# Gated recurrence with a ternary feed-forward on one core: one power of two for each weight matrix, and the opening rearranged

**Profiler page.** How to read it: one execution, slowest core, us unless ns; L and a number is a source line. 1 busy time by engine, 2 the same in 40 slices (tenths; PEclk the granted TensorE clock), 3 DMA queues, 4 the chain that set the end, 5 groups by cost and what they waited for, 6 DMA issues and landing times.

```text
span 1307.0 us, 27070 instructions
## 1 busy us (share of the span) xinstructions
PE 1248.8 (96%) x6660; PEld 633.1 (48%) x6781; DVE 1142.0 (87%) x2649; ACT 1043.4 (80%) x1846; POOL 1013.0 (78%) x2096
## 2 busy tenths in 40 slices
PE   3999999999999999999999999999999999999885
PEld 1454555555554545555454555545555554555442
DVE  6877898998989899898998989899998989998785
ACT  4656888888888888888888888888888888887786
POOL 2125888888888888888888888888888888888744
PEclk9999999999999999999999999999999999999998
DMA  7543364555655445465544645554555654434311
GB/s 223 149 98 82 80 133 119 110 133 119 142 120 131 116 107 137 117 138 124 129 109 114 138 118 133 129 127 104 118 139 121 133 129 92 105 85 94 64 45 65
DMA packets 363026, 152.66 MB, mean 117 GB/s; under 512 B 326684, under 2 KB 329128, under 8 KB 362920
## 3 DMA queue, kind: packets, MB, share of 16 engines
q1 hardware_dynamic: 361936, 150.27, 49.4%
q10 hardware_dynamic: 984, 1.38, 0.4%
HBM read 38.08 MB, written 33.55 MB: 55 GB/s over the span
## 4 chain that ended last, share of the span: by engine, by line
PE 84%; DVE 7%; issue 5%; DMA 1%; ACT 1%; POOL 1%; DVEq 0%; SPq 0%; POOLq 0%; ACTq 0%
PE bankG L1128 24%; PE bankZ L1128 23%; PE bankH L1128 22%; PE bankF L1159 7%; PE bankY L1173 4%; PE bankK L1215 2%; PE bankK L1214 2%; DVE h_scaled L1010 1%; DVE absmax L973 1%; DMA y<-in_W_zs 1%; DVE h_lo L921 1%; DVE x_split L1017 1%; DVE bankH L1003 1%; DVE bn_stats L938 0%; DMA qT<-q 0%
## 5 line engine op out<-in xcount | busy, mean ns | idle before, releaser
L1128 PE MATMUL bankZ<-xT,wz_hi 128*128 128x512 f16 x1024 | 306.1, 381 | 1.8 <-DMA xT<-tT 1.8
L1128 PE MATMUL bankH<-xT,wh_hi 128*128 128x512 f16 x1024 | 304.6, 379 | 0.0
L610 ACT ACTIVATE bankG<-bankG,raw_biases,inverse_scales 128x512 f32<-128x512 f32 x128 | 96.1, 751 | 132.2 <-PE bankG L1128 132.2
L1128 PE MATMUL bankG<-h_hi,wg_hi 128*128 128x512 f16 x512 | 194.2, 379 | 3.8 <-DVE h_lo L921 3.5
L1128 PE MATMUL bankZ<-xT,wz_lo 128*128 128x512 f16 x512 | 194.8, 380 | 0.0
L1128 PE MATMUL bankH<-xT,wh_lo 128*128 128x512 f16 x512 | 194.0, 379 | 0.0
L1128 PE MATMUL bankG<-h_lo,wg_hi 128*128 128x512 f16 x512 | 194.0, 379 | 0.0
L1128 PE MATMUL bankG<-h_hi,wg_lo 128*128 128x512 f16 x512 | 194.0, 379 | 0.0
L517 POOL TENSOR_SCALAR q<-q_plus_magic 128x512 bf16<-128x512 f32 x118 | 176.7, 1497 | 0.1
L1128 PEld LDWEIGHTS bankH<-xT,wh_hi 128*128 128x128 f16 x1024 | 100.1, 98 | 121.2 <-DVE h_scaled L1010 0.5
L1010 DVE TENSOR_TENSOR_SCAN h_scaled<-one_minus_z,h_scaled,bankH 128x512 f32<-128x512 f32 x120 | 152.4, 1270 | 0.6
(11 more groups left out here) (186 smaller groups left out, 2970.5 us busy)
## 6 DMA issues: line engine op xcount, KB each, us to landing
x_ring<-in_x SPq DMA_DIRECT2D x32, 1024.0 KB, 5.7
out_dram<-x_ring SPq DMA_DIRECT2D x128, 256.0 KB, 2.2
xT<-x_split SPq DMA_TRANSPOSE x124, 3.2
tT<-t_split SPq DMA_TRANSPOSE x118, 3.2
qT<-q SPq DMA_TRANSPOSE x118, 2.4
raw_g<-in_W_g SPq DMA_DIRECT2D x1, 1024.0 KB, 5.6
x_ring<-in_weight ACTq DMA_DIRECT2D x1, 1024.0 KB, 5.1
y<-in_W_zf SPq DMA_DIRECT2D x1, 512.0 KB, 9.9
```

Source lines behind the costliest of these rows:

```text
L610: nc.scalar.activation(pG[:, :], pG[:, :], ACT.Sigmoid, bias=raw_b[:, 2, b:b + 1], scale=inv[:, 2, b:b + 1]).then_inc(gate_ready, 1)
L1128: last = nc.tensor.matmul(ps[:, :], *operands[n], start=n == 0, stop=n == 3 * NB - 1)
```

**Starting point.**

- median of three runs: 1310.0 us
- the profiled execution, its own time: 1308.88 us
- its span in the trace: 1307.0 us
- TensorE busy (PE): 1248.8 us, 96%
- VectorE (DVE) / ScalarE (ACT) / GpSimd (POOL) busy: 1142.0 / 1043.4 / 1013.0 us
- share of PE in the chain that ended last: 84%

**Task.**

```python
xn = layernorm(x)
z  = sigmoid(xn @ [W_zf W_zs] + b_z)
ht = xn @ [W_hf W_hs] + b_h
h  = scan(h[t] = (1 - z[t]) * h[t-1] + z[t] * ht[t])     # along the 8192 steps
y  = sigmoid(h @ W_g + b_g) * h
x  = x + layernorm(y)
t  = layernorm(x) @ Hadamard(512)
q  = round_to_4_bits(t)                                   # one scale per row
x  = x + layernorm(q @ ternary(weight).T)
```

**Change tried.** Each matrix gets one power of two instead of one per column: the largest column norm is taken with a reduction to one value per partition. ScalarE applies it as the scale operand while it writes the high half, and VectorE multiplies by it in the instruction that forms the low half; the separate multiplications of the raw weights, the transposes that turned row scales into columns, and the scaling of W_g's rows are gone. The weights are requested from ScalarE's queue, x and the biases from SyncE's; the second x block is requested once W_z has landed, W_g once W_h has. The statistics of the first eight tiles are taken in groups of two, two and four. VectorE instead of GpSimd squares W_h. W_g is squared in the opening and its high half is written in slot 3 instead of slot 4. In slots 1 and 2 the x tiles 4 to 7 are handled before the z sigmoid (ScalarE) and before z times h (VectorE) instead of at the slot's end.

```diff
+OPENED = (slice(0, 2), slice(2, 4), slice(4, 8))
...
-            def halves(dst, first, second, done):
-                for n, w in enumerate((first, second)):
-                    sp.dma_start(dst[:, :, n * D // 2:(n + 1) * D // 2],
-                                 w.rearrange("(k p) n -> p k n", p=P)).then_inc(done, 16)
             def opening():
                 load(0, 0)
-                halves(raw_z, W_zf, W_zs, got_z)
-                halves(raw_h, W_hf, W_hs, got_h)
+                for n, b in enumerate((b_hf, b_hs)):
+                    sp.dma_start(b_row[:, n * D // 2:(n + 1) * D // 2],
+                                 b.rearrange("(a n) -> a n", a=1).broadcast_to([P, D // 2])).then_inc(got_brow, 16)
+                sp.wait_ge(consts, 1)
+                for n, b in enumerate((b_zf, b_zs, b_hf, b_hs)):
+                    sp.dma_start(b_blocks[2 * n:2 * n + 2, :], b.rearrange("(k p) -> k p", p=P)).then_inc(got_b, 16)
+                sp.dma_start(b_blocks[2 * NB:3 * NB, :], b_g.rearrange("(k p) -> k p", p=P)).then_inc(got_b, 16)
+                sp.wait_ge(got_z, 32)
                 load(0, 1)
+                sp.wait_ge(got_h, 32)
+                sp.dma_start(raw_g[:, :, :], W_g.rearrange("(k p) n -> p k n", p=P)).then_inc(got_g, 16)
                 for k in range(NB):
                     x_transposed(k, k)
-                sp.dma_start(raw_g[:, :, :], W_g.rearrange("(k p) n -> p k n", p=P)).then_inc(got_g, 16)
+                sp.dma_start(had_f, had).then_inc(got_had, 16)
...
@@ GpSimd
-            def opening():
-                first_rstds(0)
-                gp.wait_ge(got_h, 32)
-                for b in range(NB):
-                    gp.tensor_tensor(sq_h[:, b, :], raw_h[:, b, :], raw_h[:, b, :], ALU.mult).then_inc(squares_h, 1)
-                first_rstds(1)
-            opening()
+            for n in range(len(OPENED)):
+                first_rstds(n)
...
@@ ScalarE
+            def halves(dst, first, second, done):
+                for n, w in enumerate((first, second)):
+                    act.dma_start(dst[:, :, n * D // 2:(n + 1) * D // 2],
+                                  w.rearrange("(k p) n -> p k n", p=P)).then_inc(done, 16)
+            halves(raw_z, W_zf, W_zs, got_z)
             act.wait_ge(consts, 1)
             nc.scalar.activation(carrier[:, 3:4], magic[:, 0:1], ACT.Sigmoid)
-            for n, b in enumerate((b_zf, b_zs, b_hf, b_hs)):
-                act.dma_start(b_blocks[2 * n:2 * n + 2, :], b.rearrange("(k p) -> k p", p=P)).then_inc(got_b, 16)
-            act.dma_start(b_blocks[2 * NB:3 * NB, :], b_g.rearrange("(k p) -> k p", p=P)).then_inc(got_b, 16)
-            act.dma_start(had_f, had).then_inc(got_had, 16)
+            halves(raw_h, W_hf, W_hs, got_h)
             def hi_half(n, raw, hi):
+                act.wait_ge(scale_set, n + 1)
                 for b in range(NB):
-                    act.wait_ge(scaled, NB * n + b + 1)
-                    nc.scalar.activation(hi[:, b, :], raw[:, b, :], ACT.Copy).then_inc(w_hi_set, 1)
+                    nc.scalar.activation(hi[:, b, :], raw[:, b, :], ACT.Copy, scale=power[:, n:n + 1])\
+                        .then_inc(w_hi_set, 1)
...
-                    act.wait_ge(cols, 2)
-                    act.wait_ge(got_g, 16)
-                    for b in range(NB):
-                        nc.scalar.activation(sq_g[:, b, :], raw_g[:, b, :], ACT.Square, scale=g_rows[:, b:b + 1])\
-                            .then_inc(squares, 1)
-                if s == 4:
+                if s == 3:
                     hi_half(2, raw_g[:, :, :], wg_hi)
...
+                for k in first_tiles(s):
+                    norm_x(k, k, None, None)
+                    x_hi(k, k)
                 if active(s):
                     z_sigmoid(s, j % NB)
                 if active(s + QV):
...
-                for k in first_tiles(s):
-                    norm_x(k, k, None, None)
-                    x_hi(k, k)
...
                 hi_half(1, raw_h, wh_hi)
+                act.wait_ge(got_g, 16)
+                for b in range(NB):
+                    nc.scalar.activation(sq_g[:, b, :], raw_g[:, b, :], ACT.Square).then_inc(squares, 1)
...
@@ VectorE
-            def powers(n, row, square):
+            def largest(n, ps):
+                ve_.wait_ge(norms, n + 1)
+                link(v.tensor_reduce(peak[:, n:n + 1], ps[:, :], AX.X, ALU.max, apply_absolute_value=True))
+            def power_of_two(n):
                 top = (TOP, HTOP, TOP)[n]
-                row, square = row.bitcast(I32), square.bitcast(I32)
-                link(v.tensor_scalar(row, square, 1, 0x7F800000, ALU.logical_shift_right, ALU.bitwise_and))
-                v.tensor_scalar(row, row, -1.0, float((189 + top) << 23), ALU.mult, ALU.add)\
-                    .then_inc(scale_row, 1)
-            def scale_block(n, b, raw, row):
-                ve_.wait_ge(scale_row, n + 1)
-                v.tensor_tensor(raw[:, b, :], raw[:, b, :], row, ALU.mult).then_inc(scaled, 1)
+                scale, square = power[:, n:n + 1].bitcast(I32), peak[:, n:n + 1].bitcast(I32)
+                link(v.tensor_scalar(scale, square, 1, 0x7F800000, ALU.logical_shift_right, ALU.bitwise_and))
+                v.tensor_scalar(scale, scale, -1.0, float((189 + top) << 23), ALU.mult, ALU.add)\
+                    .then_inc(scale_set, 1)
             def lo_half(n, raw, hi, low):
                 for b in range(NB):
                     ve_.wait_ge(w_hi_set, NB * n + b + 1)
-                    last = v.tensor_tensor(low[:, b, :], raw[:, b, :], hi[:, b, :], ALU.subtract)
+                    last = v.scalar_tensor_tensor(low[:, b, :], raw[:, b, :], power[:, n:n + 1], hi[:, b, :],
+                                                  ALU.mult, ALU.subtract)
                 last.then_inc(weights, 1)
-            def column(ps):
-                return ps[:, :].rearrange("p (b t) -> p b t", b=NB)[:, :, 0]
...
+                group = OPENED[n]
+                for k in range(group.start, group.stop):
+                    first_stats(k)
+                ve_.wait_ge(stat_x, group.stop)
+                for k in range(group.start, group.stop):
                     last = v.bn_aggr(mv0[:, k, :], st0[:, k, :])
                 last.then_inc(mv_open, 1)
...
             def opening():
-                for k in range(NB):
-                    first_stats(k)
                 first_batch(0)
+                first_batch(1)
                 ve_.wait_ge(got_brow, 32)
-                link(v.scalar_tensor_tensor(b_row[:, :], b_row[:, :], 2.0, b_row[:, :], ALU.mult, ALU.mult))
-                link(v.tensor_scalar(b_row[:, :], b_row[:, :], TINY, None, ALU.max))
-                ve_.wait_ge(norms, 1)
-                powers(0, rows[:, 0, :], pZ[:, :])
+                link(v.tensor_reduce(peak[:, 3:4], b_row[:, :], AX.X, ALU.max, apply_absolute_value=True))
+                link(v.scalar_tensor_tensor(peak[:, 3:4], peak[:, 3:4], 2.0, peak[:, 3:4], ALU.mult, ALU.mult))
+                link(v.tensor_scalar(peak[:, 3:4], peak[:, 3:4], TINY, None, ALU.max))
+                largest(0, pZ)
+                power_of_two(0)
+                x_lo(0, 0)
+                ve_.wait_ge(got_h, 32)
                 for b in range(NB):
-                    if b % 2 == 0:
-                        x_lo(b // 2, b // 2)
-                    scale_block(0, b, raw_z, rows[:, 0, :])
+                    if b == 2:
+                        x_lo(1, 1)
+                    v.tensor_tensor(sq_h[:, b, :], raw_h[:, b, :], raw_h[:, b, :], ALU.mult).then_inc(squares_h, 1)
                 for k in (2, 3):
                     x_lo(k, k)
+                largest(1, pH)
+                link(v.scalar_tensor_tensor(peak[:, 1:2], peak[:, 1:2], 2.0 * D, peak[:, 3:4], ALU.mult, ALU.add))
+                power_of_two(1)
                 lo_half(0, raw_z, wz_hi, wz_lo)
-                ve_.wait_ge(norms, 2)
-                link(v.scalar_tensor_tensor(rows[:, 1, :], pH[:, :], 2.0 * D, b_row[:, :], ALU.mult, ALU.add))
-                powers(1, rows[:, 1, :], rows[:, 1, :])
-                for b in range(NB):
-                    scale_block(1, b, raw_h, rows[:, 1, :])
                 z_columns()
                 lo_half(1, raw_h, wh_hi, wh_lo)
                 h_columns()
-                for k in range(NB, OPEN):
-                    first_stats(k)
-                first_batch(1)
+                first_batch(2)
                 ve_.wait_ge(cols, 2)
             def ahead(s):
                 if s == 2:
-                    ve_.wait_ge(norms, 3)
-                    powers(2, rows[:, 0, :], pG[:, :])
+                    largest(2, pG)
+                    power_of_two(2)
                 if s == 3:
-                    ve_.wait_ge(scale_row, 3)
-                    for b in range(NB):
-                        v.scalar_tensor_tensor(raw_g[:, b, :], raw_g[:, b, :], g_rows[:, b:b + 1], rows[:, 0, :],
```

(104 more changed lines are left out.)

**Predicted.** TensorE was taken to bound the kernel from slot 5 on, so only the opening and slots 0 to 4 counted: 4.7 - 2.8 + 1.8 + 1.5 = 5.2 us saved, giving 1304.8 us, range 1301.2 to 1307.9.

**After the run.** New time over old: 1.023, so slower.

The changed kernel takes 1339.0 us (median of four runs, 1337.8 to 1342.0) against 1309.7 us for the kernel before: 1.023 times as long, 95% interval 1.0217 to 1.0243. It is 29 us slower; 1304.8 us was forecast. The profiled execution took 1337.8 us, its span is 1335.9 us.

What follows compares the result with a forecast made beforehand.

Steps and rivals of the forecast that it cites:

- The step that failed: Slot 5 on: TensorE binds, its matmuls unchanged, so only the opening and slots 0 to 4 move the end, savings arriving whole.
- The opening: Opening and slots 0 to 4: gains less new waits were to save 5.2 us in all.
- x and W_z asked for side by side: Opening: with the second x block held back, both x and W_z land by about 10 to 10.5 us.
- ScalarE begins the first x tile at 13.8 us: Opening: statistics in pairs let x tile 0 begin near 13.8 us, 2.0 us sooner than 15.79.
- the first z product at 24.2 us: Opening: last tile's transpose, not the weights, releases the first z product at about 24.2 instead of 28.87 us, gaining 4.7.
- new waits of 1.8 and 1.0 us: Slots 1 and 2: two x tiles before the z sigmoid make TensorE wait about 1.8 and 1.0 us more.
- the old wait of 1.78 us ahead of slot 4: Ahead of slot 4: the 1.78 us wait for the last transpose goes.
- 1.5 us of idle and column transposes: Behind the wait ahead of slot 4: about 1.5 us of idle and of column transposes goes.
- The rival: Opening: shared bandwidth leaves no gain, new waits in slots 1 and 2 cost about 1 us net, 1311.0 us; no separate chance.

**Why the prediction was wrong.**

**The main cause.** The changed kernel is 29 us slower because its loop on ScalarE starts five instructions earlier in the instruction stream, so that each of 11 backward branches waits 4.8 us for code. With five idle instructions put back ahead of ScalarE's loop it took 1300.1 us instead of 1339.0; and the old kernel with only five bias transfers moved off ScalarE took 1346.6 us instead of 1308.2. At each such branch ScalarE's high half of h comes late, then VectorE's low half, and TensorE waits some 2.8 us ahead of the gate product (32.2 us in 12 waits; 1.8 of them lies behind the loop and is in the old trace too); after three of the 11 waits its granted clock also fell to half.

The sum closes. The 11 waits are 30.4 us in the trace. Each is really some 0.16 us longer, an estimate: a matmul's record lasts 0.38 us while twelve in a row take 2.59 us, 0.22 each. That is 1.8 us. The three stretches at half clock cost 5.1 us. Together this is 37.3 us, as much as the stretch from item 24 to item 120 took more than with the five instructions put back (950.9 against 913.6 us). Less 3.3 us that VectorE's loop gained, 3.85 of the opening and 1.3 behind item 120 it leaves the 28.9 us between the spans.

**The step that failed** was "the change leaves the slots' matmuls alone. So only the opening and slots 0 to 4 can move the end", which put the loop's term at nothing; it was 34.0 us (950.9 against 916.9 between items 24 and 120). The matmuls were indeed the same. But the loop's place in each engine's code was moved by what the diff does ahead of it. Eight transfers left ScalarE's stream, four came in and one wait went, so that 444 instructions stand ahead of its loop instead of 449. The rows that would have warned were in the old trace: VectorE stood idle for up to 1.7 us at the head of the iterations with nothing to wait for ("issue"), and 88 transfers of instructions ran. VectorE's loop was already being fetched anew at every branch (with it 20 places further on they fell from 87 to 33), while ScalarE's was not. The forecast read neither. They would have told of the effect, but not that five instructions fewer bring ScalarE into it.

The Trainium skill, "Runtime: NRT & Kernel Launch", Instruction fetch mechanics, says that instructions are prefetched in sequence, and that a taken branch whose target is no longer in the small window of held blocks forces a fetch before execution goes on. The traces agree with that: 4.8 us of idle and about five more transfers of 8192 bytes at each backward branch with ScalarE's loop of 267 instructions in a bad place, neither in a good one. The page's blocks of 16 KiB are not what ScalarE's and VectorE's queue shows here; there each transfer has 8192 bytes, and the good position came back after 128 instructions.

**The loop's other term.** Not foreseen either: VectorE's loop also moved by five, which took away its second wait (some 0.6 us) at each branch and made the loop 3.3 us faster: with ScalarE's loop alone put back the scans of items 24 and 120 lay 913.6 us apart, against 916.9 in the old kernel; with both loops put back, 916.6. So the new operands made the loop neither cheaper nor dearer.

**The opening** had the right sign and was too large: 3.85 us gained by item 24, not 5.2. The size is uncertain: the four profiled executions of the changed opening with at most five instructions added on ScalarE were 3.85 to 6.3 us ahead there, and the 5.2 lies within that.

- Forecast: x and W_z asked for side by side land by 10 to 10.5 us. x was there at 7.29 us instead of 9.08, but W_z at 12.95, barely before the 13.70 of the old kernel. The new requests, with the second x block held back, helped x and hardly the matrix that ScalarE waits for. In those four executions W_z came between 11.9 and 14.0 us.
- Forecast: ScalarE begins the first x tile at 13.8 us. It was 15.04, since ScalarE had first to square the late W_z.
- Forecast: the first z product at 24.2 us, 4.7 sooner, released by the last tile's transpose. That transpose did release it, but its first weight load came at 25.91 us, 3.0 sooner. This is the term that was mis-sized.
- Not forecast: the first z and h products took 0.4 us more behind that start, at a granted clock that became full only at 31.3 us. They ended at 33.92 us instead of 36.47.
- Forecast: new waits of 1.8 and 1.0 us, as ScalarE handles two x tiles before the z sigmoid in slots 1 and 2. They came, before the z products of slots 2 and 3, at 0.93 and 0.71 us.
- Forecast: the old wait of 1.78 us ahead of slot 4 goes, and 1.5 us of idle and column transposes. The wait went; of the rest some 1.2 us came, by what is left of the 3.85 (an estimate).

**The rival** that the forecast named, two queues sharing a bandwidth that brings x no sooner than W_z came before, so that the opening gains nothing, was half true of W_z (0.75 us sooner), not of x, and explains part of the miss in the opening and none of the 29 us.

**What to carry to other kernels.**

When a change adds or removes instructions ahead of a loop, on any engine, compare the start of each iteration in the two timelines: idle "issue" at every backward branch, and a number of instruction transfers that grows with the iterations, mean that the loop's place in the code and not its work has changed. Try a few idle instructions ahead of the loop before the change is judged: here five of them turned 2.3% slower into 0.7% faster. Of these 8 us 3.3 were again the place of code, VectorE's; with both loops where they had been the change was worth 3.7 us, 0.3%, far less than the effect of where the code lies.

**What was not expected of the hardware.**

- ScalarE's loop of 267 instructions ran without waits behind 449 and 577 earlier instructions, and waited at each branch behind 444 and 567 (the changed kernel with idle instructions added to make 577 took 1302.1 us, with ten fewer 1336.0). VectorE's of 283 waited behind 563 and 558 and not behind 578. GpSimd's of 233 showed no wait at a branch. A rule fits all of this: code comes in blocks of 128, a loop is fetched anew at each branch where it touches four of them, and ScalarE's 449 lies in the first five places of a block. It takes the blocks of both engines to be cut at the same counts. The exact edge of the blocks was not searched for, so the rule is one that fits, not one that is proved.
- The price differs by engine and place: 4.8 us a branch on ScalarE, in one piece or as 3.3 and 1.2 us; 1.5 us on VectorE, with 0.6 us more behind 563 instructions than behind 558. In no run was ScalarE's loop in a bad place and VectorE's in a good one, so it is open whether VectorE's transfers, on the same queue, lengthen ScalarE's 4.8 us.
- After three of the changed kernel's waits TensorE's granted clock fell to 0.50, 1.2 GHz instead of 2.4, for 3.4 us each; the first time it had stood idle for 2.62 us and resumed 1.3 us before. The three followed waits of 2.62, 3.03 and 2.81 us, while eight other waits of 2.61 to 2.98 us were followed by none. A half-speed stretch of 3.4 us costs 1.7 us, so three cost 5.1 us. In the windows view of the changed kernel:

```profile
396.50:399.90 3.40, 3.40 (x10) 1.19 (x9) 3.18 (x6) 2.67 (x4) 3.32 (x7) 0.51 0.72 163
635.50:638.90 3.40, 3.40 (x9) 1.22 (x8) 3.17 (x6) 2.62 (x4) 3.32 (x7) 0.50 0.72 164
874.40:877.80 3.40, 3.40 (x9) 1.22 (x8) 3.20 (x6) 2.62 (x4) 3.32 (x7) 0.50 0.72 161
```
